# The retrieval's last product in three fp32r passes over parts that GpSimd cuts

## The chip, the cores and the metric
The kernel runs on one core of a Trainium2 chip. The measure is the device time of one execution in microseconds (us). PE is TensorE (its weight loads have a row of their own, PEld), DVE is VectorE, ACT is ScalarE, POOL is GpSimd, SP issues DMAs.

## The reference
Two layers run over 2048 tokens of 256 features: a linear attention and a mixture of experts, then a scan and a retrieval layer, with a layernorm after each. The change lies in the retrieval layer, which is the last part. Cut to what matters:

```python
h = act(hidden @ W_up.T + b_up) @ W_down.T + b_down
q = (h @ W_q.T)                                  # two halves, 8 heads
scores, idx = lax.top_k(sim(q, keys), 8)         # per half
sc, pk = lax.top_k(all pair sums, 8)             # per head
indices = take_along_axis(all_indices, pk)       # 64 of 2048 rows per token
z = silu(h . down_embed[indices] * softmax(sc))
out = einsum('bthk,bthkd->btd', z, up_embed[indices])
x = layernorm(x + out)
```

The kernel takes no rows out of `up_embed`. It builds for each tile of 128 tokens a dense matrix W that holds z at the chosen places (2048 x 128, zero elsewhere), and the last einsum is then W times the whole table `up` (2048 x 256).

## The kernel before
All engines' programs are written out by hand in one block of `retrieval_phase`, without loops on the chip, and every wait is a semaphore that the code names. There are 16 tiles (`TILES`), and `ROWS` is 16: W and `up` lie as 16 slabs of 128 rows. Iteration I works on several tiles at once. In it PE runs, in this order: `gather(I)` (192 small matmuls, L1905, which need the marks `is_b` of the tile), up to I = 9 a `private_product` (L1969), the first quarter of `product(I-1)`, `select(I)` (L1918), then `fill_z` and `lower_z` of the next tile (L1859, L1866) with the other three quarters of `product(I-1)` between them, `scatter(I)` (L1928, needs `spread`), `scores(I+3)` (L1876), `flip(I)` (L1938) and, up to I = 8, `rise_product` (L1958).

ACT copies what `flip` made into W with four instructions (L2030), one for each quarter of the tokens. `product(T)` is 16 matmuls (L1946), each of one slab of W (128 x 128, stationary) with one slab of `up` (128 x 256, moving), both fp32, summed in one PSUM bank. It waits for `W_ready`, the four copies. The trace holds two records for each of these matmuls, so 32 for a tile.

DVE runs once for each iteration: `marks(I)`, which makes `is_b` (four instructions, L2147), `of_a` (L2138) and `of_b` (two, L2131); `normalize` and the eight best scores of a later tile (L2191); up to I = 9 `keep_h` (L2273, L2275); `weigh`, which waits for `select` (L2160, L2163); the places (L2197), `cut` with the four `spread` instructions (L2182); `bests` and `look_up` (L2211 to L2256); at four iterations `normalize_out` (L2300), and `add_out` (L2280). All inputs of `is_b`, `of_a` and `of_b` lie in SBUF and are bf16; `is_b` has one of them and a scalar for each partition, the others have two.

GpSimd has nothing to do in this block. Elsewhere in the kernel it does what the change lets it do here: L269 rounds an fp32 weight to an fp32r "high" part, and L271 subtracts that from the weight, in place, for the "rest". Attention, projection and mixture of experts then multiply in three fp32r passes (high by high, high by rest, rest by high), one record a pass, as in L358 to L360.

## Time and profile before

| what | us |
|---|---|
| median of 3 runs (1884.06 to 1893.62) | 1889.96 |
| the profiled execution | 1888.3 |
| its span, first to last instruction | 1886.5 |

| engine | busy us | share | instructions |
|---|---|---|---|
| PE | 1696.0 | 90% | 16332 |
| DVE | 1162.3 | 62% | 2902 |
| ACT | 879.1 | 47% | 1576 |
| POOL | 555.1 | 29% | 467 |

Shares over the whole span mix stages. The retrieval block is the last 565 us, from 1321 us on. There PE is busy over 90% of the time and DVE over 80%, so which of them ends the stage is read from the chain of waits, stretch by stretch. The rows below come from the chain, from the waits, from groups of instructions and from the timeline. A busy PE row is modelled at its end; the step from one start to the next is what a matmul costs.

### The profile page before, as it was taken

The numbers are of one execution on the slowest core, as the hardware profiler recorded it, in microseconds if no ns is written. First come the engines' busy times: TensorE is split into PE (matmuls) and PEld (weight loads), VectorE is DVE, ScalarE is ACT, GpSimd is POOL, SyncE is SP. The second block draws the span as 40 slices with busy tenths as digits, with TensorE's granted clock in tenths as the row PEclk, the third lists the DMA queues.
The fourth block names the chain that finished last, engine by engine and source line by source line (L and its number), as shares of the span: only waits on it lengthen the run. The fifth ranks groups of instructions, "written<-read, shape, count | busy, mean of one in ns | idle before, by whom it ended". The sixth has DMA issues, their size and how long they took to land. (4 is left out here: it accounts for less than half of the span.)

```text
span 1886.5 us, 41922 instructions
## 1 busy us (share of the span) xinstructions
PE 1696.0 (90%) x16332; PEld 1321.6 (70%) x16332; DVE 1162.3 (62%) x2902; ACT 879.1 (47%) x1576; POOL 555.1 (29%) x467
## 2 busy tenths in 40 slices
PE   7999999999999897699997987667899999899998
PEld 6888888888888686487766664224477786677777
DVE  1034434444343476223799989990898798799994
ACT  4433233333333343355776665432465555456563
POOL 2223423333342600730677878540000000000000
PEclk9999999999999899799999988897999999999999
DMA  2000000000000300622544544344212112112120
GB/s 95 19 1 26 21 4 25 25 11 14 25 22 3 114 1 3 215 89 70 169 134 145 158 127 113 105 103 127 91 47 92 47 47 86 64 47 93 59 92 24
DMA packets 74788, 129.98 MB, mean 69 GB/s; under 512 B 13520, under 2 KB 40272, under 8 KB 72408
## 3 DMA queue, kind: packets, MB, share of 16 engines
q1 hardware_dynamic: 73532, 126.09, 21.4%
q10 hardware_dynamic: 1116, 1.98, 0.3%
q8 instruction: 93, 1.52, 0.3%
q14 instruction: 47, 0.39, 0.1%
HBM read 125.28 MB, written 2.77 MB: 68 GB/s over the span
## 5 line engine op out<-in xcount | busy, mean ns | idle before, releaser
L1285 POOL TENSOR_TENSOR mo_sb_bx<-mo_sb_dtx,mo_sb_bs 128x1024 f32<-128x1024 f32 x64 | 153.3, 2396 | 87.9 <-DMA mo_sb_bs<-mo_bc 34.8
L541 POOL TENSOR_TENSOR g_sb_squares_sum<-g_sb_squares_sum,at_sb_qT 128x512 f32<-128x512 f32 x64 | 81.8, 1278 | 309.9 <-ACT at_sb_qT L472 309.9
L2045 ACT ACTIVATE re_sb_z<-re_ps_misc 128x512 bf16<-128x512 f32 x192 | 107.4, 594 | 128.9 <-PE re_ps_misc L1859 85.9
L1472 DVE TENSOR_TENSOR mo_ps_h<-mo_ps_h,mo_sb_gate 128x512 f32<-128x512 f32 x100 | 69.6, 696 | 116.1 <-ACT mo_ps_h L1321 116.0
L1480 DVE TENSOR_TENSOR_SCAN mo_ps_a<-mo_ps_a,mo_sb_bx 128x512 f32<-128x512 f32 x104 | 123.1, 1216 | 0.8 <-POOL mo_sb_bx L1285 0.5
L1946 PE MATMUL re_ps_out<-re_sb_up,re_sb_W 128*128 128x256 f32 x512 | 122.1, 383 | 0.9 <-ACT re_sb_W L2030 0.9
L503 DVE COPY at_sb_state<-at_ps_state_sum 128x128 f32<-128x128 f32 x64 | 18.6, 290 | 168.8 <-PE at_ps_state_sum L417 168.8
L1946 PEld LDWEIGHTS re_ps_out<-re_sb_up,re_sb_W 128*128 128x128 f32 x512 | 96.9, 193 | 20.1 <-issue 5.7
L512 DVE SCALAR_TENSOR_TENSOR g_sb_gated<-at_ps_out,at_sb_nw,g_sb_gated 128x512 f32 x64 | 48.1, 751 | 94.3 <-ACT at_sb_qT L472 94.3
L1334 ACT ACTIVATE mo_sb_gatedL<-mo_ps_h 128x512 fp32r<-128x512 f32 x100 | 59.9, 599 | 92.4 <-PE mo_ps_h L1151 92.0
L1142 PE MATMUL mo_ps_h<-mo_sb_xH,mo_sb_w1H 128*128 128x512 f32 x200 | 89.1, 446 | 12.6 <-DVE all_sb_x_part L1466 8.7
L472 ACT ACTIVATE at_sb_qT<-at_ps_out 128x512 f32<-128x512 f32 x64 | 38.2, 597 | 127.4 <-PE at_ps_out L433 127.4
L1402 ACT ACTIVATE mo_ps_a<-mo_sb_dt,mo_sb_decay 128x512 f32<-128x512 f32 x104 | 71.3, 693 | 48.5 <-DVE mo_sb_hc L1492 48.1
L1299 POOL TENSOR_TENSOR mo_sb_y<-mo_sb_y,mo_sb_hc 128x1024 f32<-128x1024 f32 x38 | 93.8, 2468 | 0.0
L1905 PEld LDWEIGHTS re_ps_wheel<-re_sb_is_b,re_sb_z 128*32 128x32 bf16 x3072 | 71.7, 198 | 26.6 <-issue 26.6
L1905 PE MATMUL re_ps_wheel<-re_sb_is_b,re_sb_z 128*32 128x128 bf16 x3072 | 74.8, 257 | 16.9 <-issue 16.4
L497 DVE TENSOR_TENSOR at_sb_weights<-at_ps_score,at_sb_tbl 128x512 f32<-128x512 f32 x128 | 81.9, 681 | 5.1 <-PE at_ps_score L404 5.1
L1162 PE MATMUL mo_ps_acc<-mo_sb_gatedH,mo_sb_w2H 128*128 128x512 f32 x200 | 81.1, 406 | 2.6 <-DVE all_sb_xT L1498 2.6
L1217 PE MATMUL mo_ps_acc<-mo_sb_hc,all_sb_ident 128*128 128x512 f32 x92 | 52.8, 705 | 34.0 <-DVE mo_sb_hc L1492 31.2
L458 ACT ACTIVATE at_sb_kT<-at_ps_k 128x512 f32<-128x512 f32 x64 | 38.3, 599 | 94.8 <-PE at_ps_k L378 94.8
L447 ACT ACTIVATE at_sb_v<-at_ps_v 128x256 f32<-128x256 f32 x128 | 42.2, 381 | 85.1 <-PE at_ps_v L360 85.0
L1163 PE MATMUL mo_ps_acc<-mo_sb_gatedL,mo_sb_w2H 128*128 128x512 f32 x200 | 81.2, 406 | 0.0
(275 smaller groups left out, 4771.4 us busy)
## 6 DMA issues: line engine op xcount, KB each, us to landing
re_sb_b_all<-re_b SPq DMA_DIRECT2D x16, 2048.0 KB, 8.3
mo_sb_bs<-mo_bc SPq DMA_DIRECT2D x64, 256.0 KB, 4.1
mo_sb_cs<-mo_bc SPq DMA_DIRECT2D x64, 256.0 KB, 4.2
mo_sb_gate<-mo_gates SPq DMA_DIRECT2D x36, 256.0 KB, 3.3
mo_sb_w<-in_w_dram SPq DMA_DIRECT2D x10, 640.0 KB, 9.2
at_sb_w<-in_qkv_w_dram SPq DMA_DIRECT2D x18, 256.0 KB, 3.1
mo_sb_gate<-mo_gates SPq DMA_DIRECT2D x20, 192.0 KB, 2.7
mo_sb_gate<-mo_gates SPq DMA_DIRECT2D x16, 224.0 KB, 3.1
```

The lines of the kernel that those rows point to most:

```text
L497: nc.vector.tensor_tensor(weights[:, h, :].rearrange("p (t q) -> p t q", t=CHUNKS), ps_score[h][:, :].rearrange("p (t q) -> p t q", t=CHUNKS),
L541: nc.gpsimd.tensor_tensor(part, part, qT[n][:, :], ALU.add).then_inc(summed, 1)
L1142: nc.tensor.matmul(ps_h[n % NP][:, :], w1H[:, c, fs], xH[i % 2][:, c, :], start=(c == 0), stop=False)
L1162: nc.tensor.matmul(to, w2H[:, f, of], gatedH[n % NH][:, :], start=(f == 0), stop=False)
L1163: nc.tensor.matmul(to, w2H[:, f, of], gatedL[n % 2][:, :], start=False, stop=False)
L1285: nc.gpsimd.tensor_tensor(bx[l % 2][:, :, :], dtx[:, :, :], bs[l % NS][:, :].unsqueeze(1).broadcast_to([P, KD, BLK]), ALU.mult).then_inc(b ...
L1299: nc.gpsimd.tensor_tensor(y[i % 2][:, :, :], to, hc[l % 2][:, :, :], ALU.add).then_inc(y_added, 1)
L1402: nc.scalar.activation(bank[:, :], dt[i % 2][:, d, :], ACT.Exp, scale=decay[:, d, n:n + 1]).then_inc(a_ready, 1)
L1480: nc.vector.tensor_tensor_scan(bank[:, :], bank[:, :], bx[l % 2][:, d, :], 0.0, ALU.mult, ALU.add).then_inc(scanned, 1)
L1905: last = nc.tensor.matmul(wheel[g * 2 * ROWS:(g + 1) * 2 * ROWS, j * P:(j + 1) * P], z[:, n, :, :, token].rearrange("p a r -> p (a r)"), i ...
L1946: last = nc.tensor.matmul(ps_out[:, 0:DM], W[:, a, :], up[:, a, :], start=(a == 0), stop=(a == ROWS - 1))
L2045: nc.scalar.activation(z[:, n, :, 4 * j:4 * j + 4, :], misc[j % 2][:, :].rearrange("p (r a t) -> p a r t", r=4, a=2), ACT.Copy).then_inc(S ...
```

## The change
`product` runs 48 matmuls for a tile instead of 16: for each slab WH by upH, WH by upL and WL by upH, all fp32r. `upH`/`upL` are cut once at the block's start, WH and WL for each tile; upL and WL lie where `up` and W lay (`sb_both` gives one memory under two types). GpSimd cuts in four parts (`of_part`, four slabs each): a copy to the high part, and after a wait on its own semaphore a subtraction. It starts a tile when all four copies of W are there, and `product` waits in each quarter for that quarter's parts. Two further buffers share memory: `found` is `hit`, and `lifted` is `pulled`; and in `private_phase` one semaphore serves for two.

```diff
-        up = s.sb("up", [P, ROWS, DM])
+        up, upL = s.sb_both("up", [P, ROWS, DM])
+        upH = s.sb("upH", [P, ROWS, DM], FP32R)
-        found = s.sb("found", [P, 2, K_HEAD, SLOTS], BF16)
+        found = hit
-        W = s.sb("W", [P, ROWS, P])
+        W, WL = s.sb_both("W", [P, ROWS, P])
+        WH = s.sb("WH", [P, ROWS, P], FP32R)
-        lifted = s.sb("lifted", [P, QT, P])
+        lifted = pulled
...
                 def product(T, part):
                     if part == 0:
-                        after(pe, "W_ready", (T + 1) * QUARTERS)
                         after(pe, "added", T)
+                    after(pe, "cut_ready", W_cut(T, part))
                     for a in range(part * ROWS // 4, (part + 1) * ROWS // 4):
-                        last = nc.tensor.matmul(ps_out[:, 0:DM], W[:, a, :], up[:, a, :],
-                                                start=(a == 0), stop=(a == ROWS - 1))
+                        nc.tensor.matmul(ps_out[:, 0:DM], WH[:, a, :], upH[:, a, :], start=(a == 0), stop=False)
+                        nc.tensor.matmul(ps_out[:, 0:DM], WH[:, a, :], upL[:, a, :], start=False, stop=False)
+                        last = nc.tensor.matmul(ps_out[:, 0:DM], WL[:, a, :], upH[:, a, :], start=False,
+                                                stop=(a == ROWS - 1))
...
+            @block.gpsimd
+            def _(pool):
+                pool.wait_ge(tables_loaded, TABLES * 16)
+                for part in range(QUARTERS):
+                    r = of_part(part)
+                    nc.gpsimd.tensor_copy(upH[:, r, :], up[:, r, :]).then_inc(S["cut_ready"], 1)
+                    after(pool, "cut_ready", 2 * part + 1)
+                    nc.gpsimd.tensor_tensor(upL[:, r, :], up[:, r, :], upH[:, r, :].bitcast(FP32), ALU.subtract
+                                            ).then_inc(S["cut_ready"], 1)
+                for T in range(TILES):
+                    after(pool, "W_ready", (T + 1) * QUARTERS)
+                    for part in range(QUARTERS):
+                        r = of_part(part)
+                        nc.gpsimd.tensor_copy(WH[:, r, :], W[:, r, :]).then_inc(S["cut_ready"], 1)
+                        after(pool, "cut_ready", W_cut(T, part) - 1)
+                        nc.gpsimd.tensor_tensor(WL[:, r, :], W[:, r, :], WH[:, r, :].bitcast(FP32), ALU.subtract
+                                                ).then_inc(S["cut_ready"], 1)
```

On PE, at the first quarter of the first tile's product, there stands before:

```order
L1969 MATMUL re_ps_turned<-re_sb_rise,re_sb_wd 128x512
L1946 MATMUL re_ps_out<-re_sb_up,re_sb_W 128x256 [waits re_W_ready]
L1946 MATMUL re_ps_out<-re_sb_up,re_sb_W 128x256 x3
L1918 MATMUL re_ps_wheel<-re_sb_twin,re_sb_pulled 64x64 [waits re_pull]
L1918 MATMUL re_ps_wheel<-re_sb_twin,re_sb_pulled 64x64 x15
```

and after, in the same place, where `re_sb_up_part` is upL and `re_sb_W_part` is WL (the lines are those of the changed file; the three matmuls stand there four times, once for each slab of the quarter):

```order
L1983 MATMUL re_ps_turned<-re_sb_rise,re_sb_wd 128x512
L1958 MATMUL re_ps_out<-re_sb_upH,re_sb_WH 128x256 [waits re_cut_ready]
L1959 MATMUL re_ps_out<-re_sb_up_part,re_sb_WH 128x256
L1960 MATMUL re_ps_out<-re_sb_upH,re_sb_W_part 128x256
...
L1930 MATMUL re_ps_wheel<-re_sb_twin,re_sb_pulled 64x64 [waits re_pull]
L1930 MATMUL re_ps_wheel<-re_sb_twin,re_sb_pulled 64x64 x15
```

Nothing moved past another step of PE; the wait is for GpSimd instead of ACT.

GpSimd's program ended before with L1285 of the scan and a branch. After, it goes on in the retrieval block:

```order
L1092 UNCONDITIONAL_BRANCH
L2027 UNCONDITIONAL_BRANCH [waits barrier_Pool_Activation_PE_DVE_SP_gather]
L2032 CAST re_sb_upH<-re_sb_up 128x1024 [waits re_tables_loaded]
L2034 TENSOR_TENSOR re_sb_up_part<-re_sb_up,re_sb_upH 128x1024 [waits re_cut_ready]
...
L2040 CAST re_sb_WH<-re_sb_W 128x512 [waits re_W_ready]
L2042 TENSOR_TENSOR re_sb_W_part<-re_sb_W,re_sb_WH 128x512 [waits re_cut_ready]
```

The first pair stands there four times, the second pair 64 times, four for each tile. The programs of DVE, ACT and SP keep their order. DVE's, around the place where a tile's W has just been made, is in both kernels as it stands here before:

```order
L2256 CAST re_sb_split<-re_sb_split 128x128 [waits re_turned,re_b_stored,re_step]
L2147 TENSOR_SCALAR re_sb_is_b<-re_sb_b_all,re_sb_own 128x2048 [waits re_gathered,re_b_spread]
L2147 TENSOR_SCALAR re_sb_is_b<-re_sb_b_all,re_sb_own 128x2048 x3
L2138 TENSOR_TENSOR re_sb_of_a<-re_sb_wide,re_sb_splitT 128x1024 [waits re_spread_ready,re_turned_ready]
L2131 TENSOR_TENSOR re_sb_of_b<-re_sb_rows,re_sb_splitT 128x4096 [waits re_scattered]
L2131 TENSOR_TENSOR re_sb_of_b<-re_sb_rows,re_sb_splitT 128x4096
L2260 TENSOR_REDUCE re_sb_total<-re_sb_soft 128x8 [waits re_soft_ready]
```

Nothing moved here either; what is new is that GpSimd works beside these instructions.

## Rows read from the trace of the kernel before

**Rows 1.** Chain that ended last, 1500 to 1690 us: start us, us, what

```profile
1511.03 1.73 PE re_ps_out L1946 x8
1544.53 1.73 PE re_ps_out L1946 x8
1563.66 2.95 issue
1567.73 3.50 PE re_ps_turned L1969 x4
1602.77 1.91 PE re_ps_turned L1969 x4
```

**Rows 2.** The same chain, 1690 to 1890 us

```profile
1701.73 2.73 DVE re_sb_is_b L2147 x4
...
1873.47 7.19 PE re_ps_out L1946 x32
```

**Rows 3.** Waits of DVE, 1384 to 1680 us: us in total, times, longest

```profile
DVE re_sb_masked L2160 <- PE re_ps_wheel L1918: 18.0, 16, 3.1
DVE re_sb_h L2275 <- PE re_ps_turned L1969: 14.0, 3, 7.4
DVE re_sb_h L2273 <- PE re_ps_turned L1969: 6.3, 2, 5.6
```

**Rows 4.** Timeline of DVE: first and last marks of two stretches

```profile
1385.02 2.74 DVE L2147 TENSOR_SCALAR re_sb_is_b<-re_sb_b_all,re_sb_own 128x2048 bf16<-128x2048 bf16 x4
1822.60 2.73 DVE L2147 TENSOR_SCALAR re_sb_is_b<-re_sb_b_all,re_sb_own 128x2048 bf16<-128x2048 bf16 x4
```

**Rows 5.** Timeline of PE in the attention, fp32r passes of 256 columns

```profile
501.14 0.28 PE L359 MATMUL at_ps_v<-at_sb_wv_part,all_sb_x_part 128*128 128x256 f32 x1
502.33 0.28 PE L360 MATMUL at_ps_v<-at_sb_wvH,all_sb_xT_part 128*128 128x256 f32 x1
```

**Rows 6.** GpSimd's cuts of 512 elements: duration ns min/median/max

```profile
L269 POOL CAST at_sb_wH<-at_sb_w x18: 603/616/622, 92.1 to 626.3; 128x512 fp32r<-128x512 f32 x18
L271 POOL TENSOR_TENSOR at_sb_w_part<-at_sb_w,at_sb_wH x18: 1269/1278/1297, 92.8 to 627.1; 128x512 fp32r<-128x512 f32 x18
```

**Rows 7.** Line L1541, min/median/max ns, and one meeting with GpSimd (timeline)

```profile
L1541 DVE TENSOR_SCALAR all_sb_x<-all_sb_x,mo_sb_mv,mo_sb_rstd x16: 400/408/2450, 1033.9 to 1279.6; 128x256 f32<-128x256 f32 x16
...
1033.58 2.40 POOL L1285 TENSOR_TENSOR mo_sb_bx<-mo_sb_dtx,mo_sb_bs 128x1024 f32<-128x1024 f32 x1 [2.66 <-issue]
1033.95 5.19 DVE L1541 TENSOR_SCALAR all_sb_x<-all_sb_x,mo_sb_mv,mo_sb_rstd 128x256 f32<-128x256 f32 x4
```

**Rows 8.** Line L787, min/median/max ns, and a meeting with GpSimd's cuts (timeline)

```profile
L787 DVE TENSOR_TENSOR pr_sb_GL<-g_sb_gated,pr_sb_GH x64: 625/693/1223, 641.4 to 733.3; 128x512 fp32r<-128x512 f32 x64
...
640.77 0.40 POOL L723 CAST all_sb_xT_part<-pr_sb_wo 128x256 fp32r<-128x256 f32 x1
641.25 0.72 POOL L725 TENSOR_TENSOR pr_sb_wo_part<-pr_sb_wo,all_sb_xT_part 128x256 fp32r<-128x256 f32 x1
641.45 3.02 DVE L787 TENSOR_TENSOR pr_sb_GL<-g_sb_gated,pr_sb_GH 128x512 fp32r<-128x512 f32 x3 [7.96 <-ACT pr_sb_GH L763]
641.91 0.86 POOL L723 CAST all_sb_xT_part<-pr_sb_wo 128x256 fp32r<-128x256 f32 x1
642.85 1.06 POOL L725 TENSOR_TENSOR pr_sb_wo_part<-pr_sb_wo,all_sb_xT_part 128x256 fp32r<-128x256 f32 x1
```

**Rows 9.** Two DVE lines that run beside GpSimd: ns min/median/max

```profile
L900 DVE MAX8 ro_sb_top<-ro_sb_score x16: 158/159/178, 760.6 to 761.7; 128x8 f32<-128x16 f32 x16
L1472 DVE TENSOR_TENSOR mo_ps_h<-mo_ps_h,mo_sb_gate x100: 682/700/700, 781.2 to 1152.5; 128x512 f32<-128x512 f32 x100
```

**Rows 10.** Timeline at 1627 us: W's copies and DVE's marks

```profile
1627.08 2.06 ACT L2030 ACTIVATE re_sb_W<-re_ps_wheel 128x512 f32<-128x512 f32 x4
1627.36 2.72 DVE L2147 TENSOR_SCALAR re_sb_is_b<-re_sb_b_all,re_sb_own 128x2048 bf16<-128x2048 bf16 x4
1630.60 4.49 DVE L2131 TENSOR_TENSOR re_sb_of_b<-re_sb_rows,re_sb_splitT 128x4096 bf16<-128x4096 bf16 x2
```

More of the change, by code:

```diff
@@ L1657, in private_phase @@
             "keys_loaded", "up_loaded", "up_product", "up_ready"))
-        h_product, k_product = s.sem("h_product"), s.sem("k_product")
+        h_product, k_product = s.sem("h_product"), up_product
         with nc.Block() as block:
@@ L1699, in _ @@
                 for m in range(UPT):
-                    act.wait_ge(up_product, m + 1)
+                    act.wait_ge(up_product, m + 2)
                     if m >= NB:
@@ L1798, in retrieval_phase @@
                  "b_stored b_spread is_b_ready of_b_ready of_a_ready z_filled z_ready gathered masked_ready "
-                 "zs_ready c_ready spread_ready scattered W_ready pull selected lift flipped up_product up_ready h_used h_kept out_product added spread root normed step").split()
+                 "zs_ready c_ready spread_ready scattered W_ready pull selected lift flipped up_product up_ready h_used h_kept out_product cut_ready added spread root normed step").split()
         S = {n: s.sem(n) for n in names}
@@ L1818, in group, with W_cut, of_part @@
             return slice(NORM_STARTS[g], NORM_ENDS[g] + 1)
+        UP_CUTS = 2 * QUARTERS
+        W_CUTS = 2 * QUARTERS
+        def W_cut(T, part):
+            return UP_CUTS + T * W_CUTS + 2 * part + 2
+        def of_part(part):
+            return slice(part * ROWS // QUARTERS, (part + 1) * ROWS // QUARTERS)
         def cut_order(j, n):
```

## The prediction

> **What bounds the kernel now.** I read the chain of waits first, in the retrieval block, since the page's shares mix stages. Three stretches stand out there.
>
> From 1385 to 1680 us nearly every piece of the chain is PE's. The period of a tile is 33.5 us (1544.53 less 1511.03, the same quarter of the product in two tiles) [rows 1]. Three of these nine tiles also hold a stretch in which PE waits for nothing that the profile shows: 2.95 us at 1563.66, after which the private product takes 3.50 us where it takes 1.91 in other tiles [rows 1]. DVE waits for PE in this stretch, 18.0 + 14.0 + 6.3 = 38.3 us [rows 3]. So from the first marks of tile 1 to those of tile 10, 1701.73 - 1385.02 = 316.7 us [rows 2, 4], DVE has about 278.4 us of work, 30.9 a tile. PE leads, but DVE is only 2.6 us a tile behind.
>
> From 1701.73 to 1822.60, tiles 10 to 13, the chain is mostly DVE's. There is no private and no rise product any more, so PE is the shorter one. The four tiles take 120.9 us, 30.2 each [rows 2, 4].
>
> In the last 65 us PE leads again, and the run ends in a whole product by itself, 7.19 us for 32 records [rows 2].
>
> **PE's part: a small gain.** A quarter of the product costs 1.73 us on the chain, 8 records [rows 1], a tile 4 x 1.73 = 6.9. The new quarter is 12 fp32r passes of 256 columns with 128 x 128 weights. The attention runs just these, and their starts go from 501.14 to 502.33 in ten steps, 0.119 us a step, weight loads hidden [rows 5]. So 12 x 0.119 = 1.43 us a quarter and 5.7 a tile: PE saves 1.2 us a tile. PE's loop becomes 32.3 us.
>
> **GpSimd's part: eight instructions a tile.** A copy of 512 elements takes 0.62 us and a subtraction 1.28 [rows 6], so a pair 1.9 and a tile 4 x 1.9 = 7.6 us, beginning when W's last copy ends. Does PE wait for them? Between W's copies and the product stand the rise product, the gather and the private product. One tile's private product starts at 1602.77 [rows 1], so the next one's would at 1636.3, and its product 1.9 us later, 9 us behind the end of W's copies at 1629.14 [rows 10]: all four pairs are done by then. From tile 10 on only the gather is left between them, but then the first quarter needs just one pair, and `select` and `fill_z` part it from the second. So PE doesn't wait, even with some delay; waits of 1 us a tile there would cost nothing either, as long as PE is ahead of DVE. The last tile has no cover: from W ready to the end of the product it took 7.2 us, and will take four pairs and one quarter, 7.6 + 1.4 = 9.0, so +1.9. The cut of `up` (four pairs of twice the size, some 15 us) runs from 1321 us, when the first product is 70 us away; I take it at nothing, and up to 2 us if it holds up the first `look_up`.
>
> **DVE's part: what decides.** W gets ready just when DVE makes its marks: the copies end at 1627.08 + 2.06 = 1629.14, the marks begin at 1627.36 and `of_b` ends at 1635.1 [rows 10]. So GpSimd reads SBUF while DVE runs `is_b` x4, `of_a` and `of_b` x2. What happens when both work out of SBUF stands elsewhere in this trace. A DVE TENSOR_SCALAR over SBUF takes 400 ns alone and up to 2450, and four of them, begun at 1033.95 while GpSimd was in an instruction of 2.40 us, took 5.19 instead of 4 x 0.41 = 1.6 [rows 7]. The same cut on smaller tiles met DVE's subtraction of two SBUF inputs at 641.45: three instructions took 3.02 us, at 625 ns each they would be 1.88, and GpSimd's own 0.40 and 0.72 became 0.86 and 1.06 [rows 8]. They take turns, and both lose. Instructions with one SBUF input of this kind, as MAX8, or with an input in PSUM don't change (158/159/178 and 682/700/700) [rows 9].
>
> GpSimd is idle in this block, so the trace has no bf16 marks beside it, and their price is bounded. The low end is zero (GpSimd gets in only between DVE's instructions), the high end the whole 7.6 us a tile. Which of GpSimd's eight instructions fall among the marks? With turns taken, seven marks leave room for six, three pairs (5.7 us alone); the fourth falls into the searches and PSUM work behind, which don't mind. Of those 5.7 us DVE pays nearly all if it goes as with the long instruction, 2.05 of 2.40 in one step [rows 7], and I bound it by all. By the cuts that are most like these it pays 3.02 - 1.88 = 1.14 for about 0.40 + 0.72 + 0.72, 0.6 of it [rows 8]. That gives 3.4 to 5.7 us a tile. I take 4.2, nearer to the cuts.
>
> The Trainium skill, SBUF — State Buffer, section "Who interferes with whom", says that a DVE instruction with two SBUF inputs, or in a two-port mode, and a GpSimd instruction that reads SBUF exclude each other for the whole instruction; it makes no difference of types. By that the marks are held up as the fp32 rows show, and the chance of the first rival below shrinks; no run before shows it for bf16.
>
> **The sum.** Tiles 1 to 9: DVE needs 278.4 + 9 x 4.2 = 316.2, so 35.1 a tile, and now stands over PE's 32.3: the bound changes sides. A stall of PE costs the wait and the slow product behind, 2.95 + 3.50 - 1.91 = 4.5 [rows 1]; I take all three at that. What exceeds the 2.8 us of slack stays, 3 x 1.7 = 5.1. That makes 321.3 against 316.7, +4.6. Tiles 10 to 13: DVE is the bound already, +4 x 4.2 = +16.8; I take off 0.8 for what DVE may still wait for PE there, +16.0. Tiles 14 and 15: DVE has no searches left and PE leads, so 1.2 at most is gained; I take -0.7. The last product +1.9. Sum +21.8. The profiled execution took 1888.3 (span 1886.5 and 1.8 around it), so 1910.1; it is 1.7 under the median of the runs shown, 1889.96, and I put the forecast between the two ways of counting, at 1911. By the same steps 3.4 us a tile give +13.8, 1902, and 5.7 give +36.8, 1925.
>
> The shared buffers cost nothing: `found` is written by the next DVE instruction in line and waits for it as before, and `lifted` is written when `scatter` is over, long after `select` has read `pulled`; no wait is added for either. DVE's add stands behind the product, which comes no later.
>
> **Rivals.**
> *No interference in this stage* (the bf16 marks run beside GpSimd). Then DVE needs 30.9 and PE 32.3: -1.2 x 9 = -10.8 in tiles 1 to 9, nothing in 10 to 13, -0.7 and +1.9 behind: about 1879. For it: no row shows these forms side by side. Against: two different forms are held up in rows 7 and 8. Chance 0.10.
> *Little of it falls on the marks.* If PE is late, as when its matmuls go slower behind the new waits for DVE (the private product took 3.50 instead of 1.91 after 2.95 us of idling [rows 1]), W gets ready in the middle of the marks and only two pairs meet them: at 0.6 of 3.8, 2.3 a tile. DVE then needs 33.2; tiles 1 to 9 are 278.4 + 20.7 + 10.8 of stalls, -6.8; tiles 10 to 13 +8.4; +1.2 behind: about 1891, no change. Chance 0.17.
> *All of it is paid.* If PE is early, W is ready before the marks, and GpSimd's first pairs meet `look_up`'s dozen short SBUF instructions, the rest the marks: 7.6 a tile: 278.4 + 68.4 in tiles 1 to 9, +30.1, then +29.6 in 10 to 13 and +1.2: about 1949. For it: PE will be ahead of DVE by 2.8 us. Against: `scatter` needs DVE's `spread`, which keeps W's copies within some 2 us of the marks. It decides from the point where W is ready over 3 us ahead of the marks. Chance 0.09.
> *The change doesn't do what it says*, the passes running at fp32's price: 48 x 0.216 = 10.4 us a tile, which the rows of the attention exclude (0.119) [rows 5]. Not above 0.01.
>
> **How the numbers follow.** The forecast has 0.64, with a range of its own from 1902 to 1925. About 0.5% (9.4 us) is what a measurement of this kernel can tell from no change, so faster is under 1881 and slower over 1899. Slower: the forecast and *all paid*, 0.72 with rounding down for the forecast's lower edge. Same: 0.17, the second rival. Faster: 0.11. For eight in ten I take in the second rival and the forecast, and some way towards the full price: 1889 to 1930.
>
> **What would show it.** Right: `is_b`, `of_a` and `of_b` together take some 4 us more a tile, single `of_a` go from 0.7 to over 1.2 us, MAX8 and `masked` stay as they are; GpSimd's pairs take over 1.9 us in the block; DVE's waits for `select` shrink from 18 us to nearly none [rows 3] and PE gets waits for `spread` or `is_b`; a quarter of the product starts its passes every 0.119 us. Wrong: marks at their old durations, or waits of PE for GpSimd in tiles before the last.

## The result

| kernel | median us | runs from to | ratio to before, 95% interval |
|---|---|---|---|
| before | 1889.28 | 1884.06 to 1893.62 | |
| changed | 1912.40 | 1909.75 to 1914.53 | 1.0121 (1.0098 to 1.0143) |

The changed kernel is 1.2% slower, by some 23 us. Its profiled execution has a span of 1912.7 us, 26.2 more than before. The first line below is from its page, the busy time by engine. The other two are the shares of the span that the chain of waits holds by engine, in the kernel before and then in the changed one.

```profile
PE 1690.9 (88%) x16588; PEld 1332.8 (70%) x16588; DVE 1207.7 (63%) x2902; ACT 878.3 (46%) x1576; POOL 762.4 (40%) x603
...
PE 20%; DVE 7%; issue 1%; ACT 1%; ACTq 0%; DVEq 0%
...
DVE 20%; PE 7%; issue 2%; POOL 1%; ACT 1%; POOLq 0%; DVEq 0%; ACTq 0%
```

The chain goes back over some 30% of the span, about the length of the retrieval block. PE held most of it before, and DVE holds it now. DVE has the same 2902 instructions as before and is busy 45 us longer (1162.3 before). PE has lost 5 us. Next, groups by line in the trace of the changed kernel (min/median/max ns, first and last start, shape):

```profile
L2179 DVE TENSOR_SCALAR re_sb_is_b<-re_sb_b_all,re_sb_own x64: 735/754/1831, 1358.1 to 1870.8; 128x2048 bf16<-128x2048 bf16 x64
L2170 DVE TENSOR_TENSOR re_sb_of_a<-re_sb_wide,re_sb_splitT x16: 686/1126/1848, 1360.7 to 1871.5; 128x1024 bf16<-128x1024 bf16 x16
L2163 DVE TENSOR_TENSOR re_sb_of_b<-re_sb_rows,re_sb_splitT x32: 2284/2692/3429, 1361.3 to 1875.2; 128x4096 bf16<-128x4096 bf16 x32
L2192 DVE TENSOR_TENSOR re_sb_masked<-re_ps_wheel,re_sb_of_a x32: 672/680/692, 1368.7 to 1883.7; 128x512 f32<-128x512 f32 x32
L2223 DVE MAX8 re_sb_top<-re_sb_sim x256: 150/189/202, 1326.2 to 1824.1; 128x8 f32<-128x45 f32 x128
L2040 POOL CAST re_sb_WH<-re_sb_W x64: 602/1046/6207, 1389.4 to 1903.1; 128x512 fp32r<-128x512 f32 x64
L2042 POOL TENSOR_TENSOR re_sb_W_part<-re_sb_W,re_sb_WH x64: 1260/1296/3259, 1395.6 to 1903.8; 128x512 fp32r<-128x512 f32 x64
```

The marks (the first three) and GpSimd's two cuts have become long. `masked`, with one input in PSUM, and MAX8 have not. But the medians hide that the tiles are of two kinds. In tile 11 GpSimd's first cast comes ahead of the marks (timelines of GpSimd and of DVE; this answers to [rows 10]):

```profile
1741.72 0.61 POOL L2040 CAST re_sb_WH<-re_sb_W 128x512 fp32r<-128x512 f32 x1 [17.94 <-ACT re_sb_W L2062]
1742.41 1.76 POOL L2042 TENSOR_TENSOR re_sb_W_part<-re_sb_W,re_sb_WH 128x512 fp32r<-128x512 f32 x1
...
1749.60 2.67 POOL L2040 CAST re_sb_WH<-re_sb_W 128x512 fp32r<-128x512 f32 x1
1752.36 3.19 POOL L2042 TENSOR_TENSOR re_sb_W_part<-re_sb_W,re_sb_WH 128x512 fp32r<-128x512 f32 x1
...
1742.27 5.21 DVE L2179 TENSOR_SCALAR re_sb_is_b<-re_sb_b_all,re_sb_own 128x2048 bf16<-128x2048 bf16 x4
1747.40 1.11 DVE L2170 TENSOR_TENSOR re_sb_of_a<-re_sb_wide,re_sb_splitT 128x1024 bf16<-128x1024 bf16 x1
1748.43 5.99 DVE L2163 TENSOR_TENSOR re_sb_of_b<-re_sb_rows,re_sb_splitT 128x4096 bf16<-128x4096 bf16 x2
```

Cuts and marks alternate, and the seven marks take 12.15 us instead of 7.73. In tile 10 the cast comes later, and nothing alternates:

```profile
1711.51 5.17 POOL L2040 CAST re_sb_WH<-re_sb_W 128x512 fp32r<-128x512 f32 x1 [23.59 <-ACT re_sb_W L2062]
1716.76 1.26 POOL L2042 TENSOR_TENSOR re_sb_W_part<-re_sb_W,re_sb_WH 128x512 fp32r<-128x512 f32 x1
...
1708.48 2.73 DVE L2179 TENSOR_SCALAR re_sb_is_b<-re_sb_b_all,re_sb_own 128x2048 bf16<-128x2048 bf16 x4
1711.12 0.69 DVE L2170 TENSOR_TENSOR re_sb_of_a<-re_sb_wide,re_sb_splitT 128x1024 bf16<-128x1024 bf16 x1
1711.72 4.49 DVE L2163 TENSOR_TENSOR re_sb_of_b<-re_sb_rows,re_sb_splitT 128x4096 bf16<-128x4096 bf16 x2
```

The marks are as short as before, and one cast of 0.6 us stands for 5.17, until the marks are over. A tile is numbered here by its marks; the W that is cut beside them is that of the tile before. I call the first kind *taking turns* and the second *shut out*. Tiles 1, 8, 10 and 12 are shut out, tiles 2 to 7, 9, 11, 13 and 14 take turns. Both kinds cost time, in different places. The chain that ended last, in tile 10 and in tile 11 (start us, us, what):

```profile
1711.51 5.18 POOL re_sb_WH L2040
1716.76 1.27 POOL re_sb_W_part L2042
1718.17 0.36 PE re_ps_out L1958
1719.83 2.04 PE re_ps_wheel L1930 x64
1721.89 0.70 DVE re_sb_masked L2192
...
1742.27 5.21 DVE re_sb_is_b L2179 x4
1747.48 1.03 DVE re_sb_of_a L2170
1748.51 5.91 DVE re_sb_of_b L2163 x2
```

Where the cast is shut out, the product's first quarter waits for GpSimd, the selection (`L1930`) stands behind it on PE, and `masked` starts 12.55 us after the first mark instead of 10.0. Where they take turns, DVE itself is late.

DVE's waits from 1384 to 1700 us, which answer to [rows 3], and the waits of others for the second cut (us, times):

```profile
DVE re_sb_h L2307 <- PE re_ps_turned L1983: 10.9, 2, 5.9
DVE re_sb_masked L2192 <- PE re_ps_wheel L1930: 5.0, 4, 2.8
...
  PE re_ps_out L1958: 9.8, 6
```

DVE waits 22 us less for PE there, and PE now waits for GpSimd. (The window of [rows 3] ends at 1680, ahead of the last tile of its stretch; up to 1702 the kernel before has 20.4 us for `masked` and not 18.0.)

The first `is_b` of a tile in the timeline of DVE gives the sums by stretch. Before, the stretches run from 1385.02 to 1701.73 and to 1822.60 [rows 2, 4]; now from 1387.33 to 1708.48 and to 1843.59.

| stretch, us | before | changed | difference | predicted |
|---|---|---|---|---|
| to the first mark of tile 1 | 1385.0 | 1387.3 | +2.3 | 0 |
| tiles 1 to 9 | 316.7 | 321.1 | +4.4 | +4.6 |
| tiles 10 to 13 | 120.9 | 135.1 | +14.2 | +16.0 |
| tile 14 | 22.4 | 25.2 | +2.9 | -0.7 with tile 15 |
| first mark of tile 15 to the end | 41.5 | 43.9 | +2.3 | +1.9 for the product |

Of the +2.3 in the first line, 2.0 is there already ahead of the block: the last `L1541` ends at 1281.98 instead of 1280.01.

A stretch comes from one profiled execution, a median from several. Two figures below show how far single executions scatter: *shared only*, whose ratio is 1.0001, has 320.4 in tiles 1 to 9 (+3.7), and the first mark of tile 1 comes at 1378.9 in *order alone*, 6.1 us earlier than in the kernel before, though that edit acts behind it. The +4.4 of tiles 1 to 9 is of this size; the +14.2 is not.

### The profile page after: what moved, and what is told of

It reads as the page before. It is cut to its first block and busy times, and to the rows that moved or that the text cites. A ratio compares the mean times of both kernels' runs of the same rounds, so it can differ in the third digit from the quotient of the medians.

```text
span 1912.7 us, 42570 instructions
## 1 busy us (share of the span) xinstructions
PE 1690.9 (88%) x16588; PEld 1332.8 (70%) x16588; DVE 1207.7 (63%) x2902; ACT 878.3 (46%) x1576; POOL 762.4 (40%) x603
## 3 DMA queue, kind: packets, MB, share of 16 engines
q10 hardware_dynamic: 1116, 1.98, 0.3%
HBM read 125.28 MB, written 2.77 MB: 67 GB/s over the span
## 5 line engine op out<-in xcount | busy, mean ns | idle before, releaser
L2040 POOL CAST re_sb_WH<-re_sb_W 128x512 fp32r<-128x512 f32 x64 | 89.1, 1391 | 368.5 <-ACT re_sb_W L2062 368.5
L1285 POOL TENSOR_TENSOR mo_sb_bx<-mo_sb_dtx,mo_sb_bs 128x1024 f32<-128x1024 f32 x64 | 152.9, 2390 | 91.8 <-DVE mo_ps_a L1480 35.3
L1480 DVE TENSOR_TENSOR_SCAN mo_ps_a<-mo_ps_a,mo_sb_bx 128x512 f32<-128x512 f32 x104 | 123.1, 1216 | 1.0 <-POOL mo_sb_bx L1285 0.7
L2042 POOL TENSOR_TENSOR re_sb_W_part<-re_sb_W,re_sb_WH 128x512 fp32r<-128x512 f32 x64 | 108.4, 1694 | 5.1
L1142 PE MATMUL mo_ps_h<-mo_sb_xH,mo_sb_w1H 128*128 128x512 f32 x200 | 89.3, 447 | 13.1 <-DVE all_sb_x_part L1466 9.2
L472 ACT ACTIVATE at_sb_qT<-at_ps_out 128x512 f32<-128x512 f32 x64 | 38.2, 597 | 127.4 <-PE at_ps_out L433 127.4
L1958 PE MATMUL re_ps_out<-re_sb_upH,re_sb_WH 128*128 128x256 f32 x256 | 84.9, 332 | 9.8 <-POOL re_sb_W_part L2042 9.8
L1917 PEld LDWEIGHTS re_ps_wheel<-re_sb_is_b,re_sb_z 128*32 128x32 bf16 x3072 | 72.0, 198 | 24.0 <-issue 23.8
L2163 DVE TENSOR_TENSOR re_sb_of_b<-re_sb_rows,re_sb_splitT 128x4096 bf16<-128x4096 bf16 x32 | 87.1, 2760 | 0.8 <-PE re_ps_wheel L1940 0.8
L458 ACT ACTIVATE at_sb_kT<-at_ps_k 128x512 f32<-128x512 f32 x64 | 38.3, 599 | 95.3 <-PE at_ps_k L378 95.3
```

Of the source, the lines that this page charges most:

```text
L1142: nc.tensor.matmul(ps_h[n % NP][:, :], w1H[:, c, fs], xH[i % 2][:, c, :], start=(c == 0), stop=False)
L1285: nc.gpsimd.tensor_tensor(bx[l % 2][:, :, :], dtx[:, :, :], bs[l % NS][:, :].unsqueeze(1).broadcast_to([P, KD, BLK]), ALU.mult).then_inc(b ...
L1480: nc.vector.tensor_tensor_scan(bank[:, :], bank[:, :], bx[l % 2][:, d, :], 0.0, ALU.mult, ALU.add).then_inc(scanned, 1)
L1917: last = nc.tensor.matmul(wheel[g * 2 * ROWS:(g + 1) * 2 * ROWS, j * P:(j + 1) * P], z[:, n, :, :, token].rearrange("p a r -> p (a r)"), i ...
L1958: nc.tensor.matmul(ps_out[:, 0:DM], WH[:, a, :], upH[:, a, :], start=(a == 0), stop=False)
L2040: nc.gpsimd.tensor_copy(WH[:, r, :], W[:, r, :]).then_inc(S["cut_ready"], 1)
```

## The experiments

The theory: cuts and marks hold each other up, that is the price, and the passes' gain on PE is real but hidden. The rivals: the passes cost, the shared buffers cost, PE's waits for GpSimd cost, or GpSimd's work costs wherever it lies. Numbers by kernel come first; "marks" is the time of a tile's seven marks from start to end. Stretches are worked out as in the table above.

| run | median us | ratio, 95% interval | tiles 1 to 9 | 10 to 13 | 14 | 15 to end | marks |
|---|---|---|---|---|---|---|---|
| cuts only | 1897.5 | 1.0049 (1.0032 to 1.0066) | 316.6 | 130.7 | 27.7 | 41.2 | 7.7 in three tiles, else 10.8 to 12.5 |
| passes only | 1880.5 | 0.9966 (0.9949 to 0.9983) | 310.3 | 122.2 | 20.5 | 40.0 | 7.7 |
| shared only | 1889.2 | 1.0001 (0.9984 to 1.0018) | 320.4 | 122.5 | 22.4 | 41.4 | 7.7 |
| cuts late | 1904.8 | 1.0076 (1.0056 to 1.0096) | 309.3 | 139.1 | 26.7 | 43.7 | 7.7 |
| late, quarter moved | 1875.2 | 0.9923 (0.9898 to 0.9949) | 300.5 | 123.1 | 21.8 | 41.0 | 7.7 |
| more GpSimd | 1930.6 | 1.0220 (1.0197 to 1.0243) | 326.6 | 144.0 | 27.2 | 41.3 | 7.7 in three tiles, else 10.7 to 12.6 |
| after two is_b | 1895.9 | 1.0033 (1.0016 to 1.0050) | 308.4 | 132.2 | 23.8 | 43.9 | 10.7 to 10.8 |
| after four is_b | 1905.1 | 1.0087 (1.0063 to 1.0111) | 307.8 | 137.1 | 26.5 | 44.0 | 7.7 |
| order alone, fp32 | 1884.4 | 0.9955 (0.9933 to 0.9977) | 312.1 | 125.3 | 21.9 | 40.3 | 7.7 |
| passes, quarter moved | 1875.9 | 0.9909 (0.9889 to 0.9929) | 304.7 | 121.9 | 20.8 | 38.2 | 7.7 |
| changed, quarter moved | 1903.1 | 1.0056 (1.0038 to 1.0074) | 315.0 | 136.1 | 25.6 | 42.4 | 7.7 in two tiles, else 10.8 to 12.5 |
| last tile on DVE | 1872.8 | 0.9893 (0.9872 to 0.9914) | 303.0 | 123.1 | 25.9 | 40.1 | 7.7 |

Marks are those of tiles 1 to 14. Since the median of before moved from 1888.8 to 1893.0 between the sets, kernels of different sets are compared by their ratios; "by ratio" below is the ratio times 1889.28.

**Cuts only.** The product is the old one; nobody reads the parts.

```diff
+        W = s.sb("W", [P, ROWS, P])
+        WL = s.sb("WL", [P, ROWS, P], FP32R)
...
+                        after(pe, "W_ready", (T + 1) * QUARTERS)
...
-                    after(pe, "cut_ready", W_cut(T, part))
...
+                        last = nc.tensor.matmul(ps_out[:, 0:DM], W[:, a, :], up[:, a, :],
+                                                start=(a == 0), stop=(a == ROWS - 1))
```

> The last product stays in fp32 on W and up as in the kernel before; GpSimd makes the eight W parts of each tile as in the changed kernel, but into buffers that nobody reads (the up table is not cut). PE never waits for GpSimd here, so only the cuts' effect on other engines is left. Theory (the cuts and DVE's marks hold each other up): the seven marks of a tile, 7.73 us in the kernel before, take 10.8 to 13.1 us in most tiles as in the changed kernel, and the kernel takes 1908 us (1902 to 1915). Rival (the time is lost by PE, which waits for GpSimd or pays for three passes): 1889 us (1885 to 1893), whatever the marks take.

Between the two: 1897.5, and the marks are long as expected (`of_a` and `of_b` by line):

```profile
L2163 DVE TENSOR_TENSOR re_sb_of_a<-re_sb_wide,re_sb_splitT x16: 681/1116/1845, 1357.4 to 1861.6; 128x1024 bf16<-128x1024 bf16 x16
L2156 DVE TENSOR_TENSOR re_sb_of_b<-re_sb_rows,re_sb_splitT x32: 2278/2692/3449, 1358.0 to 1865.4; 128x4096 bf16<-128x4096 bf16 x32
```

So GpSimd's cuts lengthen DVE's marks without any new wait of PE or DVE (ACT waits for the cuts of the tile before, which are long over by then), and the rival falls. My number was too high for two reasons that the stretches suggest. The longer marks don't show in the sum of tiles 1 to 9, 316.6 against 316.7. That is not because they are free: the eight tiles other than 8 take 34.0 to 35.6 us, where before they took 31.6 to 34.1, apart from tiles 3 and 6. Those two had taken 38.6 and 39.9 with a stall of PE; here they take 34.1 and 35.6. Whether the longer marks took the stalls in, or this execution had fewer by chance, one profile doesn't tell. And tiles 12 and 13 were shut out, which is free when PE doesn't wait: tile 13 takes 29.5 as before. Tile 12 took 33.8, with a stall of PE of 2.1 us in the selection.

**Passes only.** ACT writes the high part itself.

```diff
-                    after(pe, "cut_ready", W_cut(T, part))
+                    after(pe, "cut_ready", UP_CUTS + 1)
+                    after(pe, "W_ready", (T + 1) * QUARTERS)
...
-                    nc.scalar.activation(W[:, :, :].rearrange("p r (a t) -> p a r t", a=2)[:, :, :, q * QT:(q + 1) * QT],
+                    nc.scalar.activation(WH[:, :, :].rearrange("p r (a t) -> p a r t", a=2)[:, :, :, q * QT:(q + 1) * QT],
```

> The three passes without the cuts of each tile: ACT writes its copy of W straight into the high part in fp32r, and the rest part of W is a constant zero made once, so the output lacks the rest of W. The up table is cut as in the changed kernel. Theory (the passes save PE 1.2 us a tile, GpSimd's cuts cost): marks stay at 7.73 us, a quarter of the product takes 1.4 us instead of 1.7, and the kernel takes 1879 us (1873 to 1884). Rival (the passes themselves or the larger number of instructions cost): 1889 us or more.

As the theory had it: 1880.5, a gain of 0.3%, of which 6.4 us lie in tiles 1 to 9. The passes are not what costs. But cuts only (+0.5%) and passes only (-0.3%) add up to +0.2%, and the change costs +1.2%. I read the rest as their meeting: DVE with long marks is now the slower engine, so PE's gain is hidden, and PE waits for what is shut out. The two parts aren't measured apart.

**Shared only.** The two buffers and the semaphore.

```diff
+        found = hit
...
+        lifted = pulled
```

> The kernel before with only the small edits of the change: found shares hit's memory, lifted shares pulled's, and k_product is up_product. Theory: nothing waits for any of the three, 1889 us (1886 to 1892). Rival (the shared buffers put a wait between ACT's copies and PE, or two DVE steps on one buffer are slower): over 1894 us, with the pull copies or the DVE step that multiplies hit later or longer.

1889.2, ratio 1.0001: nothing, as expected.

**Cuts late.** GpSimd keeps out of the marks.

```diff
                 for T in range(TILES):
                     after(pool, "W_ready", (T + 1) * QUARTERS)
+                    if live(T + 1):
+                        after(pool, "of_b_ready", 2 * (T + 2))
```

> The changed kernel, in which GpSimd also waits, before the cuts of a tile, until DVE has finished the marks of the next tile (the last tile has no such wait). The cuts and the marks can't meet, and PE waits for GpSimd in every tile. Theory (the marks carry the price): the marks are back at 7.73 us in all tiles; the first quarter of the product ends at about 11 us after the first mark and puts off the selection behind it by some 2.5 us, so not all of the price goes: 1898 us (1888 to 1906). Rival (PE's waits for GpSimd carry the price): more of them, so over 1914 us.

1904.8, inside the theory's range, below the changed kernel. The marks are back at 7.7 everywhere and tiles 1 to 9 take 309.3, like passes only. But tiles 10 to 13 get worse, 139.1. Waits of DVE from 1384 to 1830 us (total, times, longest):

```profile
DVE re_sb_masked L2194 <- PE re_ps_wheel L1930: 37.0, 26, 4.6
```

DVE waits for the selection, which on PE stands behind a product that waits for GpSimd. Both prices are real; this kernel swaps one for the other.

**Late, quarter moved.** As in *cuts late*, and the first quarter of the product goes behind the first `fill_z` pair.

```diff
-                    if live(I - 1):
-                        product(I - 1, 0)
                     if live(I):
                         select(I, 0)
...
-                        if live(I - 1) and part:
+                        if live(I - 1):
                             product(I - 1, part)
```

> The changed kernel with the cuts of a tile behind the marks of the next one, as in the run with late cuts, and on PE the first quarter of the product moved from before the selection to behind the first two z products, so that it no longer holds the selection up. Theory (in the changed kernel two prices alternate, marks that share with GpSimd and a selection behind a late product; the passes gain PE 1.2 us a tile, and both prices can be avoided): marks 7.73 us, tiles 1 to 9 in 309 us together as with late cuts, tiles 10 to 13 back from 139 to 121 to 125 us, the kernel 1882 us (1877 to 1889). Rival (what late cuts cost in tiles 10 to 13 comes from the cuts beside DVE's later work, not from the order on PE): tiles 10 to 13 stay at 133 us or more, over 1893 us.

1875.2: faster than both kernels, and 1.8 us below the theory's low end, since tiles 1 to 9 took 300.5 and not 309. Tiles 10 to 13 are back at 123.1. Casts and marks are as short as with nothing beside them:

```profile
L2040 POOL CAST re_sb_WH<-re_sb_W x64: 600/610/649, 1392.5 to 1861.4; 128x512 fp32r<-128x512 f32 x64
L2163 DVE TENSOR_TENSOR re_sb_of_b<-re_sb_rows,re_sb_splitT x32: 2281/2285/2294, 1358.6 to 1835.5; 128x4096 bf16<-128x4096 bf16 x32
```

**More GpSimd.** Cuts only, with eight more instructions behind them.

```diff
+                    if live(T + 1):
+                        for part in range(QUARTERS):
...
+                            nc.gpsimd.tensor_copy(more[0][:, :, :], up[:, r, 0:P]).then_inc(S["cut_ready"], 1)
...
+                            nc.gpsimd.tensor_tensor(more[1][:, :, :], up[:, r, 0:P], more[0][:, :, :], ALU.subtract
+                                                    ).then_inc(S["cut_ready"], 1)
```

> The run with cuts only (fp32 product, nobody reads the parts), with eight more GpSimd instructions of the same forms and lengths behind each tile's cuts (on the up table, into a buffer that nobody reads). They lie some 14 to 22 us after the first mark, beside the masked products, the sums and the index searches. Theory (it is the marks that take turns with GpSimd, its other work costs DVE little): marks as with cuts only, masked products at 0.68 us, 1898 us (1894 to 1904). Rival (GpSimd's work costs DVE wherever it lies): another 9 us or more, over 1906 us.

1930.6: my theory fails here, the work behind the marks is not cheap. By line, three of this kernel, then two of cuts only:

```profile
L2199 DVE TENSOR_TENSOR re_sb_zs<-re_sb_zs,re_sb_wT x16: 224/504/1234, 1368.7 to 1895.1; 128x64 f32<-128x64 f32 x16
L2206 DVE CAST re_sb_c_parts<-re_sb_c_rest x16: 195/668/1172, 1372.6 to 1896.1; 128x64 bf16<-128x64 f32 x16
L2194 DVE TENSOR_TENSOR re_sb_masked<-re_ps_wheel,re_sb_of_a x32: 668/681/692, 1365.5 to 1892.4; 128x512 f32<-128x512 f32 x32
```

```profile
L2190 DVE TENSOR_TENSOR re_sb_zs<-re_sb_zs,re_sb_wT x16: 224/225/227, 1368.5 to 1876.3; 128x64 f32<-128x64 f32 x16
L2197 DVE CAST re_sb_c_parts<-re_sb_c_rest x16: 194/195/196, 1372.5 to 1877.2; 128x64 bf16<-128x64 f32 x16
```

A product of 64 elements can wait for one whole GpSimd instruction, 1.2 us instead of 0.22, and it stands on the chain from `masked` to `spread`. In tiles 1 to 9 the marks sum to the same (96.7 us, cuts only 97.6), and these tiles take 10.0 more: 1.1 a tile. DVE's other instructions than the marks are 10.7 us longer there in sum, most of it a cast, `cand`, `zs` and `place`. In tiles 10 to 13 it is 13.3 more, of which 8.8 are marks, since here all four tiles take turns. The profiles differ by 23 us, the medians by 33: the profiled run of cuts only was 4.5 us over its median, that of this kernel 5.5 under.

**After two is_b, after four is_b.** What decides between taking turns and being shut out? GpSimd waits for a fixed point of the next tile's marks.

```diff
                     after(pool, "W_ready", (T + 1) * QUARTERS)
+                    if live(T + 1):
+                        after(pool, "is_b_ready", (T + 1) * QUARTERS + 2)
```

> The changed kernel, in which GpSimd also waits, before the cuts of a tile, until the first two of the four is_b marks of the next tile are done, so that its first cast comes some 1.5 us after the first mark in every tile. Theory (a cast that comes while a further is_b mark is to follow gets a turn, and from then on cuts and marks alternate): marks 10.7 to 11.2 us in all tiles 1 to 14, the kernel 1908 us (1900 to 1914). Rival (a cast that comes inside DVE's run of marks is shut out until the run's end): marks 7.73 us, first cast 6 us long.

The second kernel has 4 in place of 2.

> The same, but GpSimd waits until all four is_b marks of the next tile are done, so that its first cast comes beside of_a, some 2.8 us after the first mark. Theory (a cast that comes once the last is_b has begun is shut out until DVE's run of marks ends): marks 7.73 us in all tiles, first cast 5 us long, PE waits for it, and the kernel takes what late cuts take, 1904 us (1899 to 1908). Rival (it takes turns wherever it comes): marks 9 to 10 us, of_b 2.7 us or more, and over 1908 us.

Both came out as the theory said of the marks: with two, turns in all 14 tiles; with four, shut out in all 14. `of_a` and the cast by line, of the first kernel and then of the second (the second line of each is the first cast of tile 11, from GpSimd's timeline):

```profile
L2172 DVE TENSOR_TENSOR re_sb_of_a<-re_sb_wide,re_sb_splitT x16: 684/1826/1851, 1356.5 to 1850.1; 128x1024 bf16<-128x1024 bf16 x16
...
1727.03 1.03 POOL L2042 CAST re_sb_WH<-re_sb_W 128x512 fp32r<-128x512 f32 x1 [21.03 <-DVE re_sb_is_b L2181]
```

```profile
L2172 DVE TENSOR_TENSOR re_sb_of_a<-re_sb_wide,re_sb_splitT x16: 678/684/693, 1353.9 to 1854.5; 128x1024 bf16<-128x1024 bf16 x16
...
1726.41 5.34 POOL L2042 CAST re_sb_WH<-re_sb_W 128x512 fp32r<-128x512 f32 x1 [22.86 <-DVE re_sb_is_b L2181]
```

The time with four is as expected, 1905.1. With two I had expected 1908 and got 1895.9, though the marks came out as expected, so the failed step was to carry over the changed kernel's time. Its marks sum to no more, 149.1 us in tiles 1 to 14 against 150.5 here. They lie otherwise: there some tiles pay 12.1 to 13.1, here all pay 10.7. Tile by tile, where both kernels take turns in tiles 1 to 9, the period follows DVE: in tile 4 35.10 against 33.73 (marks 12.15 and 10.74), in tile 7 35.47 against 33.11 (13.14 and 10.77), in tile 5 33.10 against 33.12 (10.76 and 10.75). An earlier W is a dearer W in such tiles. Tiles 1 and 8, shut out in the changed kernel, are 1.2 and 3.2 us shorter here although their marks are 3 us longer.

**Order alone, passes with the quarter moved, changed with the quarter moved.** The move of *late, quarter moved*, on the kernel before, on passes only, and on the changed kernel.

> The kernel before, in fp32 and without GpSimd, with only the order on PE changed as in the run with late cuts and the moved quarter: the product's first quarter stands behind the first two z products, not ahead of the selection. Theory (the order alone brings the selection, and so DVE's masked product, some 1.4 us earlier in tiles 1 to 9, where PE's chain sets the end, and nothing in tiles 10 to 13, where DVE does): tiles 1 to 9 in 307 us instead of 317, the kernel 1879 us (1874 to 1885). Rival (the order alone is worth nothing, the gain of that run came from the passes and from cuts that don't meet the marks): 1889 us (1886 to 1892).

> The three passes without the cuts of each tile (ACT writes the high part, the rest part of W is a constant zero, so the output lacks the rest of W), with the moved quarter. It is what the changed kernel would be if the cuts cost nothing and held nobody up. Theory (passes and order add up, and the late cuts still cost a few us through DVE's short products beside them and the last tile): 1870 us (1865 to 1875). Rival (the late cuts cost nothing): 1875 us or more, as with late cuts and the moved quarter.

> The changed kernel with the moved quarter and nothing else: the cuts still start when W is ready and meet the marks, but the selection no longer stands behind the product. Theory (two prices alternate in the changed kernel, marks that take turns with GpSimd, and a selection behind a product that waits for cuts that were shut out; the move takes away the second alone, and brings what the order itself brings): marks 10.7 to 13 us in most tiles, tiles 10 to 13 in 129 us (before 121, changed kernel 135), the kernel 1894 us (1888 to 1901). Rival (the marks carry the whole price): 1905 us or more, tiles 10 to 13 at 134 us or more.

The order alone gives 0.45%, by ratio 1881 us, inside the theory's range. Its stretches don't show where: tiles 1 to 9 fell to 312.1 and not to 307, tiles 10 to 13 took 125.3 instead of 120.9, and 6 of the 8 us by which the profiled execution was faster lie ahead of tile 1. Its interval overlaps with that of late cuts and moved quarter, so these two aren't told apart. Passes with the order give 0.91%, by ratio 1872 us, also inside the theory's range, though the median is near the rival's 1875; that is clear of the order alone, so the passes do add to the order. Against late cuts with the moved quarter (0.77%) the intervals overlap, so what late cuts still cost isn't resolved.

The changed kernel with the quarter moved takes 1903.1, by ratio 1900, the slow end of the theory's range. Its stretches side with the rival: with the move tiles 10 to 13 all take turns, marks 10.8 to 12.2, 136.1 us. The move takes away the wait, and the marks then pay. Against passes with the same order, 0.9909, the ratio 1.0056 is 1.5% or some 28 us more: that is the price of cuts that start when W is ready, with the last tile's 4 us in it. In the old order it is 1.0121 against 0.9966, 1.6%, with PE's waits in it. The price hangs on when the cuts start: after two `is_b`, with turns in all 14 tiles, it is 1.0033 against 0.9966, 0.7%.

**Last tile on DVE.** Late cuts and the moved quarter, with DVE making the last eight parts.

```diff
+                    if I == TILES:
+                        after(dve, "W_ready", TILES * QUARTERS)
+                        for part in range(QUARTERS):
...
+                            nc.vector.tensor_copy(WH[:, r, :], W[:, r, :]).then_inc(S["cut_ready"], 1)
```

> The run with late cuts and the moved quarter, in which DVE, which has nothing else to do by then, makes the eight parts of W of the last tile in GpSimd's place. Theory (at the end PE goes at the pace of the cuts, 1.9 us a quarter on GpSimd; on DVE a quarter takes 1.0 to 1.3 us, less than PE's 1.4, so PE sets the pace): from the first mark of the last tile to the end 38.9 us instead of 41.0, the ratio to the kernel before 0.991, against 0.992 without this edit, too near to be told apart by the time alone. Rival (DVE's cuts are as slow as GpSimd's): 41 us from the first mark of the last tile.

0.9893, not told apart from the run without the edit, as expected. The timeline of DVE at the end of this run, then that of GpSimd in the run without it:

```profile
1864.84 0.43 DVE L2361 CAST re_sb_WH<-re_sb_W 128x512 fp32r<-128x512 f32 x1 [4.05 <-ACT re_sb_W L2061]
1865.30 0.69 DVE L2363 TENSOR_TENSOR re_sb_W_part<-re_sb_W,re_sb_WH 128x512 fp32r<-128x512 f32 x1
1865.91 0.42 DVE L2361 CAST re_sb_WH<-re_sb_W 128x512 fp32r<-128x512 f32 x1
...
1871.86 0.42 DVE L2311 TENSOR_TENSOR all_sb_x<-re_ps_out,all_sb_x 128x256 f32<-128x256 f32 x1 [2.67 <-PE re_ps_out L1960]
```

```profile
1855.71 0.61 POOL L2040 CAST re_sb_WH<-re_sb_W 128x512 fp32r<-128x512 f32 x1 [10.04 <-ACT re_sb_W L2062]
1856.40 1.26 POOL L2042 TENSOR_TENSOR re_sb_W_part<-re_sb_W,re_sb_WH 128x512 fp32r<-128x512 f32 x1
...
1865.19 0.42 DVE L2312 TENSOR_TENSOR all_sb_x<-re_ps_out,all_sb_x 128x256 f32<-128x256 f32 x1 [13.57 <-PE re_ps_out L1960]
```

From the first cast to the last addition 7.0 us instead of 9.5: a pair is 1.07 us on DVE (1865.91 less 1864.84) and 1.9 on GpSimd, and PE goes at its own pace, 1.4 us from one quarter's start to the next. That part of the theory holds. The stretch from tile 15 on fell only to 40.1, not to the 38.9 expected, since the way from the first mark to the first cast was 1.6 us longer in this execution.

## Why the prediction was right, point by point

The time, 1912.4, was 1.4 us from the forecast. The mechanism holds: DVE pays on the marks for GpSimd's cuts and becomes the bound. Not every term does, and that the sum comes so near is in part luck: tiles 10 to 13 have 1.8 us less than forecast, the end 4.0 more.

- **PE's gain: right.** The passes run at 0.118 us a step (median of the starts), 0.119 predicted [rows 5], and passes only shows the gain alone, 0.3%.
- **GpSimd's 7.6 us: right.** Late cuts run from 7.86 to 15.56 us after the first mark, 7.7. **"PE doesn't wait": right for tiles 1 to 9, wrong from tile 10 on.** Its wait is 3.0 us in tile 10, 3.1 in tile 12 and 3.7 at the last product, 9.8 in all. The failed step is "then the first quarter needs just one pair", which took the pair at 1.9 us; a cast that is shut out has 4.6 to 5.6 us more.
- **4.2 us a tile on the marks: right where turns are taken, and the count of tiles was wrong.** Nine of tiles 1 to 13 take turns and pay 37.4 us in all (marks less 7.73), 4.16 each. The other four pay nothing there. That instructions which meet hold each other up, read from [rows 7, 8], is true of bf16 marks too. That the mean is 4.2 is partly luck: single tiles pay 3.0 to 5.4 by when W comes, and with the cast set 1.5 us into the marks (*after two*) every tile pays 3.0.
- **Tiles 1 to 9: the right sum, +4.4 for +4.6, by luck.** Seven tiles pay 28.5 us on the marks, not nine 37.8; the difference is within the scatter of one execution (+3.7 in *shared only*). Stalls of PE show in tiles 1 and 8, at 38.3 and 40.4 us, where before they were in tiles 3, 6 and 8. In these two tiles the casts were shut out, and PE, stalled just behind them (3.1 us at 1395.77, 3.6 at 1643.57), didn't wait for them. The 278.4 us of DVE work took the waits up to 1680 from a stretch up to 1702; with 20.4 for `masked` it is 276.0, 30.7 a tile. DVE's waits for `select` fall as expected, from 20.4 us to 5.0.
- **Tiles 10 to 13: +14.2 for +16.0.** Tiles 11 and 13 pay by marks, 34.5 and 33.9 us against 29.5 (+5.0 and +4.5). Tiles 10 and 12 pay by PE's wait, 33.8 and 32.9 against 31.0 (+2.8 and +2.0). By the prediction's own list, waits for GpSimd in tiles before the last speak against it; they are there, and carry about a third of this stretch.
- **The end: +5.2, predicted +1.2.** The product's +1.9 fits: the stretch from tile 15 on has +2.3. The failed step is "tiles 14 and 15: DVE has no searches left and PE leads": tile 14's marks took 11.19 us instead of 7.73, and the tile 2.9 more.
- **The cut of `up`: right.** It meets one DVE product (0.67 to 2.77 us at 1334.47), and 0.3 us of that reaches the first mark.
- **The signs.** `masked` and MAX8 stay, and the marks and GpSimd's pairs get longer, as listed; single `of_a` reach 1.85 us, but their median is 1.13 and not over 1.2. PE's new waits were to be for `spread` or `is_b`; for `spread` it waits 1.8 us, and 31.2 us for ACT's copies of z (7.7 before), which the prediction didn't have.
- **The rivals.** *No interference* is about what passes only measured, 1879 forecast for it and 1880.5 found, without the cuts; the changed kernel does interfere. *Little falls on the marks* saw the right condition, W ready in the middle of the marks, and the wrong outcome: not two pairs meet them but none, and PE pays. The Trainium skill, SBUF — State Buffer, section "Who interferes with whom", says that two such instructions exclude each other for the length of one instruction; the turns agree (a cast of 0.61 takes 2.67 beside an `of_b` of 2.29), while a cast that stays out for two or three of DVE's instructions, 5.17 us, goes beyond what it says.

## What to carry to other kernels

In these runs work given to GpSimd was paid for by DVE where both worked out of SBUF; ask which DVE instructions run at the moment it starts, and move it behind them by a wait on one of their semaphores. A consumer must then not stand at the head of its queue: the later cuts alone left 0.8% slower, the moved consumer alone 0.6% slower, both together made 1.2% slower into 0.8% faster. Part of that the move would have given without any cuts (0.45%). A gain on one engine is worth what the next engine has in reserve, here PE's 33.5 less DVE's 30.7 us a tile, and extra work for that engine is taken from the same reserve.

## What the runs showed that I had not expected

Whether a cast takes turns with the marks or is shut out depends on when it comes. Over the six kernels whose casts can meet the marks, 85 tiles have a first cast ahead of the marks or in their first 4 us. In the 58 where it came at most 1.95 us after the first mark, the marks took 10.7 to 13.1 us. In the 27 where it came 2.03 us after or later, they took no more than 7.76, and the cast ended half a us behind them. (In five kernels the cast at tile 15 comes 6.9 to 7.0 us after the first mark, and it is shut out too.) The fourth `is_b` begins 1.98 to 2.00 us after the first in these 27 tiles. So in these runs a cast that comes before the last `is_b` gets in, and from then on the two alternate through `of_a` and `of_b` as well; once the last `is_b` runs, `of_a` and both `of_b` go by without a gap for GpSimd. Why a row of DVE instructions keeps GpSimd out in one case and gives way after each in the other is open; no run tells it.

`is_b`, with one large SBUF input, takes turns too (735/754/1831 ns), as the TENSOR_SCALAR of [rows 7] did.

The two kinds of tile also follow from one another in the changed kernel. Long marks make `masked` and the sums late, ACT's copies of z come behind them, and PE stands still until they are there. PE's waits from the first mark of tile 1 on, in the kernel before and in the changed one, then the chain from tile 11 to tile 12, and the core over 6.6 us of it (the number before the last two is the granted clock):

```profile
PE re_ps_misc L1866 <- ACT re_sb_z L2045: 7.7, 16, 0.5
...
PE re_ps_misc L1878 <- ACT re_sb_z L2077: 31.2, 23, 4.6
...
1761.67 1.09 PE re_ps_misc L1878 x2
1763.28 3.71 PE re_ps_misc L1871 x16
...
1779.79 5.17 POOL re_sb_WH L2040
...
1761.30:1767.90 6.60, 6.23 (x32) 5.30 (x33) 6.44 (x34) 3.37 (x8) 0.00 (x0) 0.50 0.00 0
```

In tile 11 PE waited 4.6 us for z, and from the end of that wait (1761.2) the granted clock was 0.5, the lower of its two levels (1.2 GHz), for 6.8 us. The 16 `fill_z` matmuls began over 3.36 us, where it is 1.78 in most others. W of that tile came 3.0 us after the first mark of tile 12, and its cast was shut out. Tiles 7 and 9 have the same 6.8 us at 0.5 behind a wait for z (3.4 and 2.5 us), and tiles 8 and 10 behind them are shut out; tile 1 too stands behind 6.8 us at 0.5. From the first mark of tile 1 on, the clock was at 0.5 for 44 us in all, 20 in the kernel before. What of the 1.2% is this clock's share no run sets apart.
